# Causal attention of one key head's four query heads in 128 by 128 blocks, with the value product split into three f32r products

### Which function is being tuned?

```python
q = (x @ wq).reshape(b, t, HQ, K)      # HQ = 16, K = 64
k = (x @ wk).reshape(b, t, HKV, K)     # HKV = 4
v = (x @ wv).reshape(b, t, HKV, V)     # V = 64
q = q * cos + _neg_half(q) * sin
k = k * cos + _neg_half(k) * sin
qg = q.reshape(b, t, G, HKV, K)        # G = 4 query heads of a key head
scores = jnp.einsum('btghk,bThk->bghtT', qg, k)
scores = jnp.where(mask, scores, -jnp.inf) / np.float32(np.sqrt(K))   # causal
p = jax.nn.softmax(scores, axis=-1)
out = jnp.einsum('bghtT,bThv->btghv', p, v).reshape(b, t, HQ * V)
return out @ wo
...
x = x + _L0_attn_ref(xn, ...) + _L0_ffn_ref(xn, ...)
```

### What does the change do?

The four query heads of a key head are handled together, in ten blocks of 128 keys by 128 queries (times four heads, 512 columns); the blocks above the diagonal don't exist. ScalarE writes every block's exponential twice, once rounded to f32r (`pt_h`, a ring of five) and once in f32 (`pt`, a ring of two), and GpSimd subtracts to make the low part `pt_l`. The values are split alike, by ScalarE and VectorE. V makes three f32r products a block (high by high, low values by high, high values by low) in place of one f32 product. Maxima are taken over several heads at once where they fit in a bank. Buffers move to make room: `xf_all` is kept in HBM (`kept_x`) and is loaded back over `qs` at the end, the weights are staged elsewhere, and the scratch of the dynamic DMA is halved.

```diff
+PRING = 5
...
-        main = [("M", r, (m, 0)), ("S", 0, (n, 0)), ("M", r, (m, 1)), ("S", 0, (n, 1)), ("M", r, (m, 2)),
-                ("S", 0, (n, 2)), ("M", r, (m, 3)), ("V", 0, n - 1) if n else ("V", -1, HQ - 1)]
+        main = [[("M", r, (m, 0)), ("S", 0, (g, 0)), ("M", r, (m, 1)), ("S", 0, (g, 1)),
+                 ("M", r, (m, 2)), ("S", 0, (g, 2)), ("M", r, (m, 3))],
+                [("M", r, (m, 4)), ("S", 0, (g, 3)), ("V", 0, (g, 0)), ("M", r, (m, 5)), ("S", 0, (g, 4)),
+                 ("M", r, (m, 6)), ("S", 0, (g, 5)), ("V", 0, (g, 1))],
+                [("M", r, (m, 7)), ("S", 0, (g, 6)), ("M", r, (m, 8)), ("S", 0, (g, 7)),
+                 ("M", r, (m, 9)), ("S", 0, (g, 8)), ("V", 0, (g, 2))],
+                [("M", r, (m, 10)), ("S", 0, (g, 9))]][u]
...
+            steps += [("T", r, m), ("V", 0, (g, NT - 1))]
...
+        BLOCKS = [(j, qt) for qt in range(NT) for j in range(qt + 1)]
+        MAXIMA = [((0, 1, 2, 3), 0), ((0, 1), 1), ((2, 3), 1)] + [((k,), qt) for qt in (2, 3) for k in range(G)]
...
+                    if kind == "S":                      # GpSimd
+                        g, k = i
+                        n = g * len(BLOCKS) + k
+                        pool.wait_ge(s_p, at("p", *(kind, rel, i)))
...
+                        nc.gpsimd.tensor_tensor(pt_l[:, n % PRING, :], pt[:, n % 2, :], pt_h[:, n % PRING, :], ALU.subtract)\
+                            .then_inc(s_pl, 1)
...
                     elif kind == "S":                    # TensorE
+                        j, qt = BLOCKS[k]
+                        bk = exp_bank[n % 2][:, :]
+                        mine = qs[:, g * G:(g + 1) * G, qt * P:(qt + 1) * P]
+                        nc.tensor.matmul(bk, tile(kh[:, g, :], j), mine, start=True, stop=False)
+                        nc.tensor.matmul(bk, tile(klo[:, g, :], j), mine, start=False, stop=False)
+                        last = nc.tensor.matmul(bk, pick_row(P, qt), negmT[:, g % 2, :], start=False, stop=(j != qt))
+                        if j == qt:
+                            last = nc.tensor.matmul(bk, ident_b, mask_kq_b.unsqueeze(1).to_broadcast([P, G, P]),
+                                                    start=False, stop=True)
...
                     elif kind == "V":
-                        for j in range(NT):
-                            block = v1[:, 2 * j + h // 2, h % 2:h % 2 + 2, :].rearrange("p a d -> p (a d)")
-                            last = nc.tensor.matmul(out_bank[:, j * P:], block, pt[:, i % 2, POFF[j]:POFF[j] + T - P * j],
-                                                    start=(j == 0), stop=(j == NT - 1), skip_group_check=True)
+                        for j, k in enumerate(mine):
+                            pe.wait_ge(s_p, at("p", "S", rel, (g, k)))
+                            src = pt_h[:, (g * len(BLOCKS) + k) % PRING, :]
+                            nc.tensor.matmul(out_bank[:, :], values_of(v1_h, j), src, start=(j == 0), stop=False)
+                            nc.tensor.matmul(out_bank[:, :], values_of(v1_l, j), src, start=False, stop=False)
+                        for j, k in enumerate(mine):
+                            pe.wait_ge(s_pl, at("pl", "S", rel, (g, k)))
+                            last = nc.tensor.matmul(out_bank[:, :], values_of(v1_h, j),
+                                                    pt_l[:, (g * len(BLOCKS) + k) % PRING, :], start=False, stop=(j == qt))
...
                     if kind == "V":                      # ScalarE
-                        nc.scalar.activation(rden[mine, :], out_bank[den, :], ACT.Copy)
-                        nc.scalar.activation(oT[mine, (i // 2) % 2, :], out_bank[num, :], ACT.Copy).then_inc(s_o, 1)
+                        for odd in range(2):
+                            mine = slice(odd * HD, (odd + 1) * HD)
+                            for dst, src in ((rden[mine, cols], out_bank[den, :]), (oT[mine, unit % 2, cols], out_bank[num, :])):
+                                last = nc.scalar.activation(dst.rearrange("p (a t) -> p a t", a=2),
+                                                            src.rearrange("p (a o t) -> p a o t", a=2, o=2)[:, :, odd, :], ACT.Copy)
...
                     elif kind == "S":                    # ScalarE
+                        nc.scalar.activation(pt_h[:, n % PRING, :], exp_bank[n % 2][:, :], ACT.Exp, scale=HD ** -0.5)
...
+                        when(act, s_pl, at("pl", "S", rel + r, (old // len(BLOCKS), old % len(BLOCKS))))
+                        nc.scalar.activation(pt[:, n % 2, :], exp_bank[n % 2][:, :], ACT.Exp, scale=HD ** -0.5)\
+                            .then_inc(s_p, 1)
...
+                    elif kind == "VP":                   # VectorE
+                        v.tensor_tensor(v1_l[mine], bk[:, :].rearrange("p (m h d) -> p m h d", m=4, h=2), v1_h[mine],
+                                        ALU.subtract).then_inc(s_ed, 1)
...
+                if b == B:                               # SyncE
+                    sp.wait_ge(s_pv, B * HKV * NT)
+                    sp.wait_ge(s_xfout, 16 * B)
+                    for k in range(B):
+                        sp.dma_start(xf_all[:, k * NT:(k + 1) * NT, :].rearrange("p n d -> p (n d)"), kept_x[k])\
+                            .then_inc(s_xfin, 16)
```

More of the change, by code:

```diff
@@ L69, in project @@
         put(n, at + 4, (kind + "L", rel, i))
-    for n, rel, i in [(1, -1, 7)] + [(2 * i + 3, 0, i) for i in range(7)]:
+    for i in range(HQ // 2):
+        n, rel = (2 * i + 2, 0) if i < HQ // 2 - 1 else (0, -1)
         for part in range(3):
-            put(n, part + 1, ("RC", rel, (i, part)))
-        put(n, 4, ("RM", rel, i))
-    put(0, 2, ("WO", -1, 6))
+            put(n, part + 2, ("RC", rel, (i, part)))
+        put(n, 5, ("RM", rel, i))
     project(0, 0, "Q", 0, 6)
     project(0, 1, "K", 0, 3)
-    put(0, 9, ("VP", 0, 0), ("VP", 0, 1))
+    put(0, 7, ("VP", 0, 0), ("VP", 0, 1))
     project(1, 1, "Q", 0, 7)
-    put(1, 9, ("WO", -1, 7))
+    put(1, 5, ("WO", -1, 7))
     put(2, 1, ("H1", -1, 0))
@@ L94, in body_steps @@
     put(4, 8, ("BE", 1, 0))
-    for i in range(HQ // 2 - 2):
-        put(2 * i + 4, 2, ("WO", 0, i))
+    for i in range(HQ // 2 - 1):
+        put(2 * i + 3, 3, ("WO", 0, i))
     put(5, 1, ("LP", 1, 0))
@@ L139, in body_steps @@
         steps += [x for a, x in side[n] if a > len(main) - 1]
[L140 to L147 removed]
+        if u == G - 1:
+            steps += [("T", r, m), ("V", 0, (g, NT - 1))]
+    return steps
+SIDE_DVE = ("Q", "K", "VP", "XN", "BL", "LP", "LD", "LR", "LY", "LG", "PC", "RK")
+SIDE_ACT = ("T", "XG", "LB", "LV", "LI", "XF")
 COUNTED = {
     "fill": SIDE_DVE + SIDE_ACT, "ed": SIDE_DVE, "ea": SIDE_ACT, "sc": ("M",), "mx": ("M",),
[2 rows of a table removed]
[2 rows of a table added]
     "var": ("LN", "LM", "H1", "LY"), "rstd": ("LN", "LM", "H1", "LY"), "norm": ("LNR", "LMR"),
@@ L304, in attention_kernel @@
         qs = sb("qs", [P, HQ, T], F32R)
-        v1 = sb("v1", [P, NT * HKV // 2, 3, HD])
-        negm = sb("negm", [P, 2, NT, 32])
+        v1_h = sb("v1_h", [P, NT * HKV // 2, 3, HD], F32R)
+        v1_l = sb("v1_l", [P, NT * HKV // 2, 3, HD], F32R)
+        negm = sb("negm", [P, 2, G, 32])
         half = sb("half", [P, NT])
         negmT = sb("negmT", [P, 2, T], F32R)
-        NPT = P * (NT * (NT + 1) // 2)
-        pt = sb("pt", [P, 2, NPT])
+        pt = sb("pt", [P, 2, T])
+        pt_h = sb("pt_h", [P, PRING, T], F32R)
+        pt_l = sb("pt_l", [P, PRING, T], F32R)
         rden = sb("rden", [P, T])
@@ L334, in attention_kernel @@
         ob = ylp
-        xf_all = sb("xf_all", [P, B * NT, D])
+        xf_all = qs[:, 0:HQ // 2, :].rearrange("p h t -> p (h t)").bitcast(F32).rearrange("p (n d) -> p n d", d=D)
         pick_all = sb("pick_all", [P, B * NT, E])
@@ L344, in attention_kernel @@
         expert = sb("expert", [P, NS], I32)
-        stage = xf_all[:, :, :].rearrange("p n d -> p (n d)")
+        stage = lin_area
         watt, wlin = stage[:, 0:NW], stage[:, NW:NW + 5 * D + LH]
         wup = lin_area[:, :].rearrange("p (e n) -> p e n", e=E)
-        wdown = pt[:, :, :].rearrange("p a n -> p (a n)")[:, 0:E * 2 * D].rearrange("p (e c n) -> p e c n", e=E, c=2)
+        wdown = carried[:, :].rearrange("p (e c n) -> p e c n", e=E, c=2)
         cmp = oT[:, :, :].rearrange("p a t -> p (a t)")
@@ L363, in attention_kernel @@
         partial = nc.dram_tensor("partial", (B, P, NT * D), F32).ap()
+        kept_x = nc.dram_tensor("kept_x", (B, P, NT * D), F32).ap()
         values = nc.dram_tensor("values", (B, P, T), F32).ap()
@@ L399, in attention_kernel @@
         s_mx = sem("s_mx")
+        s_turn = sem("s_turn")
         s_ex = sem("s_ex")
         s_p = sem("s_p")
+        s_pl = sem("s_pl")
+        s_xfout = sem("s_xfout")
+        s_xfin = sem("s_xfin")
         s_pv = sem("s_pv")
@@ L510, in repeat_values, with keep_tokens @@
```

(126 more changed lines are left out.)

16 lines of the change are left out of this document (7 added, 9 removed), and 4 rows, old and new, of the table COUNTED.

### Where does the old version spend its time?

One profiled execution on the slowest core, in us unless ns is written; L12 is line 12 of the kernel. 1 busy time (PEld: TensorE's weight loads), 2 busy tenths in 40 slices (PEclk: granted clock), 3 DMA queues, 4 the chain that ended last, 5 costly groups with the idle time before them and its releaser, 6 DMA issues.

```text
span 1741.4 us, 22716 instructions
## 1 busy us (share of the span) xinstructions
PE 1342.6 (77%) x6690; PEld 962.5 (55%) x6691; DVE 1097.0 (63%) x2082; ACT 589.8 (34%) x1168; POOL 332.4 (19%) x280
## 2 busy tenths in 40 slices
PE   2468889888888888889888988888888998605850
PEld 2246656566666566656666666656666676402430
DVE  4776786767676866786767776786768654311322
ACT  2114434333343334333333343334333444202420
POOL 2321131013111311122102210131013100051015
PEclk9679999888998898889889898989898999757985
DMA  4200200020002000020002000200020010021124
GB/s 166 55 6 1 55 1 7 1 62 0 8 1 55 7 8 1 15 47 1 8 1 61 1 8 1 61 1 8 1 61 1 1 49 7 0 67 42 55 60 121
DMA packets 30451, 48.30 MB, mean 28 GB/s; under 512 B 2816, under 2 KB 22528, under 8 KB 27904
## 3 DMA queue, kind: packets, MB, share of 16 engines
q1 hardware_dynamic: 27488, 40.00, 8.5%
q0 software_dynamic: 2848, 6.82, 1.2%
HBM read 33.18 MB, written 13.63 MB: 27 GB/s over the span
## 4 chain that ended last, share of the span: by engine, by line
issue 38%; DVE 23%; PE 19%; POOL 10%; ACT 4%; DMA 4%; DVEq 1%; POOLq 0%; SPq 0%; ACTq 0%
POOL lin_area L600 6%; PE bank L721 3%; PE bank L854 2%; DVE carried L1201 2%; DVE lin_area L1201 2%; DVE negm L1101 2%; POOL sorted_x L622 2%; DVE carried L1200 2%; POOL st L614 2%; PE bank L873 2%; DVE r_sin L1257 2%; PE bank L705 1%; PE bank L685 1%; DVE lin_area L1200 1%; DVE qs L1267 1%
## 5 line engine op out<-in xcount | busy, mean ns | idle before, releaser
L721 PE MATMUL bank<-pt,v 128*128 128x512 f32 (+3 forms) x1024 | 333.2, 472 | 0.6 <-ACT oT L923 0.6
L685 PE MATMUL bank<-kh,qs 128*128 128x128 f32 (+3 forms) x512 | 206.5, 404 | 105.6 <-DVE negm L1101 104.0
L1101 DVE TENSOR_REDUCE negm<-bank 128x1 f32<-128x128 f32 (+3 forms) x512 | 239.3, 478 | 64.6 <-PE bank L686 63.7
L721 PEld LDWEIGHTS bank<-pt,v 128*128 128x128 f32 x1024 | 201.3, 207 | 121.6 <-issue 84.5
L933 ACT ACTIVATE pt<-bank 128x384 f32<-128x384 f32 (+1 forms) x384 | 195.8, 523 | 209.4 <-PE bank L708 206.6
L600 POOL TENSOR_TENSOR lin_area<-lin_area,r_sin 128x512 f32<-128x512 f32 x96 | 133.9, 1395 | 660.4 <-DVE r_sin L1257 660.4
L705 PE MATMUL bank<-qs,kh 128*128 128x512 f32 (+3 forms) x512 | 212.9, 416 | 26.6 <-ACT negmT L940 22.6
L685 PEld LDWEIGHTS bank<-kh,qs 128*128 128x128 f32 x512 | 107.3, 210 | 129.6 <-DVE negm L1101 122.3
L707 PE MATMUL bank<-negmT,ident_r 128*128 128x512 f32 (+3 forms) x512 | 175.5, 343 | 0.0
L706 PE MATMUL bank<-qs,klo 128*128 128x512 f32 (+3 forms) x512 | 175.3, 342 | 0.0
L922 ACT ACTIVATE rden<-bank 64x512 f32<-64x512 f32 x128 | 75.7, 592 | 249.7 <-PE bank L721 248.6
(11 more groups left out here) (219 smaller groups left out, 2350.7 us busy)
## 6 DMA issues: line engine op xcount, KB each, us to landing
lin_area<-values SPq DMA_DIRECT2D x8, 1024.0 KB, 7.6
carried<-values SPq DMA_DIRECT2D x8, 1024.0 KB, 11.4
sorted_x<-ob_zero POOLq DMA_DIRECT2D x10, 256.0 KB, 12.3
xt<-sorted_x SPq DMA_DIRECT2D x10, 256.0 KB, 2.8
sorted_y<-yl SPq DMA_DIRECT2D x10, 256.0 KB, 2.3
xt<-x SPq DMA_DIRECT2D x8, 256.0 KB, 2.8
values<-xg SPq DMA_DIRECT2D x8, 256.0 KB, 2.0
partial<-ylp SPq DMA_DIRECT2D x8, 256.0 KB, 2.0
```

The lines of the kernel that those rows point to most:

```text
L685: nc.tensor.matmul(bk[:, 0:w], tile(qs[:, n, :], qt), kh[:, n // G, 0:w], start=True, stop=False)
L721: last = nc.tensor.matmul(out_bank[:, j * P:], block, pt[:, i % 2, POFF[j]:POFF[j] + T - P * j], start=(j == 0), stop=(j == NT - 1), skip_ ...
L1101: v.tensor_reduce(negm[:, h % 2, qt, n % G:n % G + 1], score_bank[qt % 2][:, 0:(qt + 1) * P], AX.X, ALU.max, negate=True).then_inc(s_mx, 1)
```

### How long did it take before?

| what | value |
| --- | --- |
| median of 3 runs | 1749.88 us |
| the profiled execution's own time | 1743.26 us |
| its span in the profile | 1741.4 us |
| TensorE (PE) busy | 1342.6 us, 77% |
| VectorE (DVE) busy | 1097.0 us, 63% |
| ScalarE (ACT) busy | 589.8 us, 34% |
| GpSimd (POOL) busy | 332.4 us, 19% |
| mean granted TensorE clock | 0.878 |

### What happened to the run time?

The kernel now needs 6.3% more time.

The changed kernel takes 1859.61 us (median of 4 runs, 1858.59 to 1861.01), against 1749.61 us before in the same comparison: a ratio of 1.0629, 95% interval 1.0611 to 1.0647. It is slower by 110 us; 1680 us (1610 to 1765) had been forecast.

What follows compares the result with a forecast made beforehand. TensorE was taken to bound the repeated part: 11 us and 4 us a batch less there, 9 of the 15 kept, 8 x 9 = 72 us saved, giving 1680 us (1610 to 1765), with 0.70 for faster.

Steps and rivals of the forecast that it cites:

- What bounds the kernel: Repeated part: TensorE bounds it, busy 156.3 us in a batch of 182 us, VectorE 128, ScalarE 68, GpSimd 33.
- The value products, 11 us a batch less on TensorE: TensorE: 128 f32 passes averaging 320 columns (about 44 us) become 120 f32r products of 512 (about 33 us).
- Fewer products, 4 us a batch: TensorE's maxima and scores: 244 products instead of 384; a fifth of each product's 155 ns fixed part shows, 4 us.
- 15 us a batch on TensorE, of which 9 were to be kept: TensorE falls to about 141 us a batch; rotations queued behind subtractions return a few microseconds as waits; 9 us stay.
- VectorE's slowing, 10 us a batch: VectorE's multiply takes 1022 ns beside GpSimd's products against 690 ns; VectorE may gain some 10 us, to about 137.
- ScalarE 96 us and GpSimd 89 us a batch: ScalarE: 80 exponentials, 64 copies, about 96 us a batch; GpSimd: 40 added subtractions of about 1.4 us, 89 in all.
- The way to the other side: In-order GpSimd delays rotations and low parts, TensorE starves, its clock falls: batch 188 us, about 1800 us; slower 0.25.
- The last batch gains nothing, the tail about stands: End of the kernel: no gain in the last batch, since ScalarE fills it; the tail's time stays about the same.
- The sum, 8 x 9 us: Whole kernel: 9 us kept in each of eight batches, 72 us saved, giving 1680 us.

### Why was the prediction wrong?

The cause of the 110 us: GpSimd's 320 subtractions of two 512-column SBUF tiles hold up VectorE. Of 133 VectorE tensor-tensor operations with two SBUF inputs of 512 columns that began while a subtraction ran, 132 ended only behind it, by 546 to 555 ns. With a power of six columns in place of each subtraction, equally long on GpSimd (1405 ns against 1392 ns) and with the same waits, the kernel took 1726.75 us instead of 1859.61 us, and VectorE's busy time fell from 1259.6 to 1114.1 us with the same instructions. TensorE's waits for VectorE fell with it, from 416 to 311 us, and so did its own busy time, from 1256.7 to 1226.2 us at a mean granted clock of 0.869 instead of 0.842.

- The Trainium skill, "SBUF — State Buffer", section "Who interferes with whom", says that a VectorE instruction with two SBUF inputs and a GpSimd instruction that reads SBUF exclude each other, that the later one is blocked and not slowed, and that `tensor_reduce` on trn2 is never concerned. The trace agrees: 132 of those 133 ended 546 to 555 ns behind the subtraction, and the one reduction of 512 SBUF columns that began under a subtraction took 686 ns, against 678 on average for its kind before. The page's section "SBUF: two separate sides" lets the first one keep the shared ports "for the whole instruction". This doesn't fit the power, which reads SBUF too: under its 1.4 us a tensor-tensor operation with two SBUF inputs took 670 to 704 ns. Here the measurement decides.

Step by step, all by the terms that the prediction used:

- **What bounds the kernel.** The prediction let TensorE set the time of a batch, since it was the busiest engine. It let VectorE gain some 10 us a batch beside that and put nothing of it into the time; only rotations queued on GpSimd were to cost a few microseconds. This is the step that failed. VectorE gained 18 us a batch, and 133 / 8 = 16.6 us a batch of it appeared in the kernel's time: TensorE, in order, waits for VectorE's maxima and for the projections and normalised tokens that VectorE finishes, and being the busiest doesn't free it from that. Stretching VectorE by 145 us (1259.6 - 1114.1) made the kernel 133 us longer.
- **The value products, 11 us a batch less on TensorE.** With single exponentials and no subtraction, three f32r products in place of one f32 product gave TensorE 26.5 us less busy time in the whole kernel, 3.3 us a batch, and the kernel 1695.3 instead of 1699.2 us, a difference that isn't clear of noise. The term was sized from the durations of single products, 707 and 431 ns, in which neighbours overlap. Back to back, the next product starts 429 ns after an f32 pass of 512 columns and some 234 ns after an f32r product (medians of these two kernels); for 80 passes against 120 products that makes 6 us a batch. The granted clock was 0.856 instead of 0.876, which may have taken the rest of it; most of what was saved turned into waiting for VectorE (298 to 320 us).
- **Fewer products, 4 us a batch.** The blocks of four heads alone, with an f32 product, cut TensorE's busy time from 1342.6 to 1257.1 us, 10.7 us a batch, and the kernel to 1699.2 us, 50 us less than before, 6.3 us a batch. This part of the change is its gain, and it was underrated. That VectorE's maxima come in 352 instructions instead of 512 goes the same way; how much of the 50 us each has wasn't measured.
- **15 us a batch on TensorE, of which 9 were to be kept.** The two terms make 14.0 us of busy time as measured (10.7 and 3.3), so the sum came out nearly right, but by luck: one term was too large and the other too small by about as much. Without the subtraction, everything else as changed, the kernel took 1704.8 us, a gain of 44 us or 5.5 us a batch where 9 had been kept.
- **VectorE's slowing, 10 us a batch.** The mechanism was named, its size was not. 1022 ns was the mean of a group in which only some operations met GpSimd: in the whole trace before, 18 of 32 such multiplies took 691 to 750 ns and 14 took 1285 to 1462 ns. The 164 tensor-tensor operations of 512 columns with two SBUF inputs that overlapped subtractions alone took 1319 ns on average, against 689 ns for those that met nothing on GpSimd. It came to 145 us in all, 18 us a batch.
- **ScalarE 96 us and GpSimd 89 us a batch.** Both sizes were about right (771 us / 8 = 96 for ScalarE, the experts' stage included; GpSimd 82 to 86 us in each 182 us, so about 91 in a batch of 198.0). The second exponential cost the kernel 9.5 us.
- **The way to the other side.** It named slower with 1800 us, by GpSimd's queue holding up rotations and low parts. The queue is real but small: with the power in its place it cost 22 us (1726.75 - 1704.82). The side was right, the mechanism was the minor one.
- **The last batch gains nothing, the tail about stands.** From the last batch's first scan on VectorE to the end the kernel took 462.4 us, before 456.7, so little of the loss lies there. But two effects cancel: without the subtraction this stretch took 438.9 us, so the last batch and the tail gained 18 us and the subtraction took 23. The sum, 8 x 9 us, counted eight batches although it said that the last one gains nothing.

The whole account, each term the difference of two kernels, in this order: blocks of four heads -50 us, three f32r products -4 (not clear of noise), second exponential +9.5, GpSimd's queue +22, the 512-column subtraction in place of a small power +133; together +110 us. In another order the terms might split otherwise.

### What carries over to other kernels?

Before work goes to an engine that looks idle, look at whom it excludes while it runs: here an idle GpSimd took the f32 subtractions at 1.39 us each, and each could hold VectorE until its end. Price such a conflict by an operation that met the other engine, in the timeline, not by the mean of a group in which some did not. And an engine that is busy for 86% of a stretch, as TensorE was before, need not set the time alone if its waits mostly end with another one: VectorE's 145 us cost 133 us, and saving 26.5 us of TensorE's busy time was worth 4 us at most.

### What did the runs show of the hardware?

- The exclusion doesn't follow how long GpSimd is busy: under a 1.39 us subtraction of 512 columns VectorE's operations with two SBUF inputs were held to its end (132 of 133), under a 1.4 us power of 6 columns not at all (194 operations, 670 to 704 ns). Operation, columns read and columns written differ together, so which of them decides isn't shown.
- It holds both ways: 55 subtractions that began with more than 0.3 us of such a VectorE operation still to run took 1.43 to 1.74 us, against a median of 1.29 us for all.
- Some operations with one SBUF input are held and some are not. A `tensor_scalar` of 64 columns took 1.16 to 1.19 us in the seven cases in which it began under a subtraction, and 195 ns in the one in which it didn't; a transpose of 512 columns took 700 to 714 ns in 30 such cases, as before the change (698 and 708 on average).
- A power on GpSimd takes 1.01 us for 128x4 and 1.4 us for 128x6 elements, as long as a subtraction of 128x512.
